# Splitting the first head's query and key weights inside the feed-forward part of a two-layer transformer kernel

## The diff under test

The halves of the first head's query and key weights, and its biases, are made in the front block, behind the hidden products of the third group. The buffers for the halves and biases, and their two semaphores, now belong to the whole program. Room for them comes from two places: the row of zeros in the front is now a part of a candidate buffer that is not yet in use, and the last layer keeps the upper half of its product matrix in the memory of the weight halves. The other heads' weights are split where they were, by the same instructions.

```diff
+@dataclass
+class HeadWeights:
+    raw: object
+    w_hi: object
+    w_lo: object
+    bias: object
+    raw_in: object
+    whi_done: object
+    wlo_done: object
+    MQKV = KT * DH
+    def upper(self, act, n):
+        act.wait_ge(self.raw_in, n * 16 + 16)
+        act.activation(self.w_hi[:, 0:2, :, :], self.raw[:, 0:2 * self.MQKV].rearrange(
+            "p (m k n) -> p m k n", m=2, k=KT), ACT.Copy).then_inc(self.whi_done, 1)
+    def biases(self, act):
+        act.activation(self.bias[:, :], self.raw[:, 3 * self.MQKV:RAW], ACT.Copy).then_inc(self.whi_done, 1)
+    def lower(self, pool, n):
+        pool.wait_ge(self.whi_done, n * 2 + 1)
+        pool.tensor_tensor(self.w_lo[:, 0:2, :, :],
+                           self.raw[:, 0:2 * self.MQKV].rearrange("p (m k n) -> p m k n", m=2, k=KT),
+                           self.w_hi[:, 0:2, :, :].bitcast(F32), ALU.subtract).then_inc(self.wlo_done, 1)
...
 def front_block(...)
-        zeros = sb("f_zeros", [P, VW])
+        zeros = cand[:, 1, 0:2, :].rearrange("p a b -> p (a b)")[:, 0:VW]
...
         # ScalarE
             for c in range(G):
                 for i in range(IT):
                     hidden(c, i)
+                if c == 2:
+                    head_w.upper(act, 0)
+                    head_w.biases(act)
...
         # GpSimd
             for c in range(G):
                 for i in range(IT):
                     hidden(c, i)
+                if c == 2:
+                    head_w.lower(pool, 0)
...
 def heads_block(...)
-        w_hi = sb("a_w_hi", [P, 2, KT, DH], F32R)
-        w_lo = sb("a_w_lo", [P, 2, KT, DH], F32R)
+        w_hi, w_lo, bias = head_w.w_hi, head_w.w_lo, head_w.bias
+        whi_done, wlo_done = head_w.whi_done, head_w.wlo_done
...
-            qk_hi_of(0)
-            bias_of()
             o_hi_of(0)
             slot(Unit(0, -1))
...
-            qkv_lo_of(0, 2, 1)
             o_lo_of(0)
             slot(Unit(0, -1))
...
 def back_block(...)
-        g_hi = sb("b_g_hi", [P, B, KT, D], F32R)
+        g_hi = halves[:, :, :, :, :].rearrange("p a b k n -> p (a b k n)").rearrange(
+            "p (b k n) -> p b k n", b=B, k=KT)
...
 def build(...)
+            halves = ahead.enter_context(nc.sbuf_tensor("a_halves", [P, 2, 2, KT, DH], F32R))
+            head_w = HeadWeights(
+                raw, halves[:, 0, :, :, :], halves[:, 1, :, :, :],
+                ahead_sb("a_bias", [P, 3]), raw_in,
+                *[ctx.enter_context(nc.semaphore("a_" + name)) for name in ("whi_done", "wlo_done")])
```

More of the change, by code:

```diff
@@ L192, in lower, with front_block @@
                               ALU.subtract).then_inc(self.tlo_done, 1)
-def front_block(nc, x, idx, lut, b_o, w_qkv, v_scr, ident_d, acc, xt_hi, xt_lo, ident, load_first_head):
+@dataclass
[19 more added lines that the diff above has]
+                           self.w_hi[:, 0:2, :, :].bitcast(F32), ALU.subtract).then_inc(self.wlo_done, 1)
+def front_block(nc, x, idx, lut, b_o, w_qkv, v_scr, ident_d, acc, xt_hi, xt_lo, ident, load_first_head,
+                head_w):
     G = 4
@@ L730, in heads_block @@
 def heads_block(nc, w_qkv, w_o, v_scr, acc, xt_hi, xt_lo, ident, raw, raw_o, cos, sin,
-                raw_in, raw_o_in, tables_in, load_last_layer, qk_hi0, norm2):
+                raw_in, raw_o_in, tables_in, load_last_layer, qk_hi0, norm2, head_w):
     QT = S // P
@@ L758, in sem @@
             return ctx.enter_context(nc.semaphore(name))
-        w_hi = sb("a_w_hi", [P, 2, KT, DH], F32R)
-        w_lo = sb("a_w_lo", [P, 2, KT, DH], F32R)
+        w_hi, w_lo, bias = head_w.w_hi, head_w.w_lo, head_w.bias
+        whi_done, wlo_done = head_w.whi_done, head_w.wlo_done
         wo_hi = sb("a_wo_hi", [P, D], F32R)
         wo_lo = sb("a_wo_lo", [P, D], F32R)
-        bias = sb("a_bias", [P, 3])
         rot_a = sb("a_rot_a", [P, 2, CH])
@@ L786, in heads_block @@
         banks = [ctx.enter_context(nc.psum_tensor(f"a_bank{i}", [P, CH], F32)) for i in range(4)]
-        whi_done = sem("a_whi_done")
-        wlo_done = sem("a_wlo_done")
         wohi_done = sem("a_wohi_done")
@@ L922, in _ @@
         def _(act):
[L923 to L930, removed]
             def o_hi_of(n):
@@ L941, in weights_qk_hi @@
                         act.wait_ge(proj_done, w.count(4, Q1 + 1))
-                        qk_hi_of(w.head(1))
+                        head_w.upper(act, w.head(1))
                 def next_bias(d):
@@ L1069, in _ @@
         def _(pool):
[L1070 to L1075, removed]
             def o_lo_of(n):
@@ L1085, in weights_qk_lo @@
                     if w.batch and w.exists() and w.has_head(1):
-                        qkv_lo_of(0, 2, w.head(1) * 2 + 1)
+                        head_w.lower(pool, w.head(1))
                 def weights_o_lo(d):
@@ L1407, in back_block @@
 def back_block(nc, w_fc_d, w_proj_d, cos_d, sin_d, out, acc, xt_hi, xt_lo, ident,
-               w_in, w_out, b_kv, b_out, gb, b_q, w_in_in, small_in, head_raw, head_raw_o, head_cos, head_sin, norm2):
+               w_in, w_out, b_kv, b_out, gb, b_q, w_in_in, small_in, head_raw, head_raw_o, head_cos, head_sin, norm2, halves):
     G = 4
@@ L2054, in load_first_head @@
                 sp.dma_start(sin[:, :], sin_t).then_inc(tables_in, 16)
-            front_block(nc, x, idx, lut, b_o, w_qkv, v_scr, ident_d, acc, xt_hi, xt_lo, ident, load_first_head)
+            front_block(nc, x, idx, lut, b_o, w_qkv, v_scr, ident_d, acc, xt_hi, xt_lo, ident, load_first_head,
+                        head_w)
             w_in_sb = ahead_sb("l_w_in", [P, KT, 3 * D])
@@ L2087, in build @@
             heads_block(nc, w_qkv, w_o, v_scr, acc, xt_hi, xt_lo, ident, raw, raw_o, cos, sin,
-                        raw_in, raw_o_in, tables_in, load_last_layer, qk_hi0, norm2)
+                        raw_in, raw_o_in, tables_in, load_last_layer, qk_hi0, norm2, head_w)
             back_block(nc, w_fc, w_proj, cos_r, sin_r, out, acc, xt_hi, xt_lo, ident,
                        w_in_sb, w_out_sb, b_kv_sb, b_out_sb, gb_sb, b_q_sb, w_in_in, small_in,
-                       raw, raw_o, cos, sin, norm2)
+                       raw, raw_o, cos, sin, norm2, halves)
 def kernel(**inputs):
```

## The computation

```python
x = L0_attn_resid_pre                       # (2, 1024, 256), float32
xn = _layernorm(x, axis=-1)
# attention, 16 heads of 128, per batch:
q = jnp.einsum('bpd,hde->bphe', xn, W_Q) + b_Q      # k, v alike
q = _apply_rotary(q, cos, sin)                      # k alike
scores = jnp.einsum('bqhd,bkhd->bhqk', q, k) / ATTN_SCALE
scores = jnp.where(causal, scores, 0)
max_v = jnp.max(jnp.abs(scores), axis=-1, keepdims=True)
attn_w = sgn * jnp.exp(sgn * scores - max_v)        # sgn = sign(scores)
attn = attn_w / (jnp.sum(jnp.abs(attn_w), axis=-1, keepdims=True) + 1e-06)
out = jnp.einsum('bqhd,hdm->bqm', jnp.einsum('bkhd,bhqk->bqhd', v, attn), W_O) + b_O
# feed-forward, weights looked up in a table of 16 values, inner size 688:
h = jax.nn.silu(gate) * up
ffn = _ghost_linear(h, down_idx, lut)
x = x + out + ffn
# layer 1: x = x + gated linear attention(layernorm(x)) + squared-relu products with ternary weights
```

## Baseline

| what | before |
|---|---|
| time, median of 3 | 1240.28 us (1239.68 to 1244.58) |
| time of the profiled execution | 1241.3 us |
| its span | 1239.6 us |
| TensorE matmul busy | 1174.7 us, 95% |
| VectorE busy | 976.3 us, 79% |
| ScalarE busy | 960.1 us, 77% |
| GpSimd busy | 929.4 us, 75% |
| mean granted TensorE clock | 0.969 |

### Profiler output for the unedited kernel

One profiled execution on the slowest core, in us unless ns is written; L12 is line 12 of the kernel. 1 busy time (PEld: TensorE's weight loads), 2 busy tenths in 40 slices (PEclk: granted clock), 3 DMA queues, 4 the chain that ended last, 5 costly groups with the idle time before them and its releaser, 6 DMA issues. The chain is left out here.

```text
span 1239.6 us, 21038 instructions
## 1 busy us (share of the span) xinstructions
PE 1174.7 (95%) x6434; PEld 982.1 (79%) x6434; DVE 976.3 (79%) x2082; ACT 960.1 (77%) x2036; POOL 929.4 (75%) x941
## 2 busy tenths in 40 slices
PE   6999899869999999999999999999999999878898
PEld 4778688657888888888888888888888888756788
DVE  6777312267999999999999999998998999688755
ACT  3788522248999999999999999999999999856422
POOL 1544422369999999999999999999999999735311
PEclk9999999978999999999999999999999999988879
DMA  6444200103011010110101101011010100001001
GB/s 215 160 172 160 103 1 1 30 1 99 9 44 35 18 52 5 48 35 18 51 2 52 34 19 44 9 52 35 18 40 13 52 22 18 18 1 61 1 18 51
DMA packets 56205, 56.36 MB, mean 45 GB/s; under 512 B 2976, under 2 KB 44320, under 8 KB 56096
## 3 DMA queue, kind: packets, MB, share of 16 engines
q1 hardware_dynamic: 55280, 54.42, 13.6%
q10 hardware_dynamic: 816, 0.60, 0.2%
HBM read 36.14 MB, written 18.87 MB: 44 GB/s over the span
## 5 line engine op out<-in xcount | busy, mean ns | idle before, releaser
L1108 POOL TENSOR_TENSOR a_g<-a_g,a_e 128x128 f32<-128x128 f32 (+7 forms) x256 | 361.6, 1428 | 5.3 <-ACT a_e L975 2.7
L1171 DVE CUSTOM_DVE_ANT_0 a_e<-a_scores,a_g 128x128 f32<-128x128 f32 (+7 forms) x256 | 189.8, 755 | 27.0 <-issue 13.3
L1200 DVE SCALAR_TENSOR_TENSOR a_rot_b<-a_bank,a_bias,a_sin 64x512 f32<-64x512 f32 x256 | 192.1, 750 | 3.7
L975 ACT ACTIVATE a_e<-a_e,a_nmax 128x128 f32<-128x128 f32 (+7 forms) x256 | 192.1, 778 | 0.0
L984 ACT ACTIVATE a_e<-a_g 128x128 f32<-128x128 f32 (+7 forms) x256 | 176.2, 688 | 13.1 <-POOL a_g L1108 12.8
L1337 PE MATMUL a_bank<-ident,a_g 128*128 128x128 f32 x1152 | 170.0, 275 | 10.1 <-DVE a_z_lo L1240 2.7
L966 ACT ACTIVATE a_g<-a_scores 128x128 f32<-128x128 f32 (+7 forms) x256 | 162.6, 650 | 17.3 <-PE a_scores L80 13.7
L1123 POOL TENSOR_TENSOR a_rot_a<-a_rot_a,a_rot_b 128x512 f32<-128x512 f32 x128 | 164.9, 1288 | 12.0 <-DVE a_rot_b L1200 11.9
L1337 PEld LDWEIGHTS a_bank<-ident,a_g 128*128 128x128 f32 x1152 | 136.3, 141 | 24.3 <-POOL a_g L1108 6.6
L1254 DVE SCALAR_TENSOR_TENSOR acc<-a_bank,a_rec,acc 128x256 f32<-128x256 f32 x256 | 106.5, 477 | 28.7 <-PE a_bank L1380 28.7
L78 PE MATMUL a_bank<-xt_hi,a_w_hi 128*128 128x512 f32 x256 | 108.3, 423 | 8.6 <-DVE a_rot_b L1200 5.0
(11 more groups left out here) (246 smaller groups left out, 3371.5 us busy)
## 6 DMA issues: line engine op xcount, KB each, us to landing
v_scr<-f_v_out SPq DMA_DIRECT2D x64, 256.0 KB, 2.4
a_v<-v_scr SPq DMA_DIRECT2D x32, 512.0 KB, 4.5
a_raw<-in_w_qkv SPq DMA_DIRECT2D x16, 385.5 KB, 3.2
acc<-in_x SPq DMA_DIRECT2D x4, 512.0 KB, 8.5
a_raw_o<-in_w_o SPq DMA_DIRECT2D x16, 128.0 KB, 2.0
out<-acc SPq DMA_DIRECT2D x8, 256.0 KB, 2.2
f_raw_v<-in_w_qkv SPq DMA_DIRECT2D x3, 518.0 KB, 4.6
f_idx<-in_idx SPq DMA_DIRECT2D x2, 688.0 KB, 10.9
```

Of the source, the lines that this page charges most:

```text
L975: act.activation(r, r, ACT.Exp, bias=nmax[:, w.batch, t:t + 1], scale=1.0).then_inc(exp_done, 1)
L1108: pool.tensor_tensor(a, a, e[:, t % 4, 0:(t + 1) * P], ALU.mult).then_inc(mult_done, 1)
L1171: dve.tensor_tensor_reduce(e[:, j % 4, 0:(j + 1) * P], scores[j % 2][:, score_columns(j)], g[:, j % 4, 0:(j + 1) * P], SCALE, 0.0, ALU.mul ...
L1200: last = dve.scalar_tensor_tensor(out=rot_b[b:b + 64, m % 2, :], in0=ps[a:a + 64, :], scalar=bias[a:a + 64, mat:mat + 1], in1=sin[a:a + 64 ...
```

## Timing with the edit

Run time stayed within half a per cent, down by 0.38%.

The changed kernel takes 1236.12 us, the median of 22 runs (1231.85 to 1242.70), against 1240.97 us for the kernel before (22 runs, 1238.24 to 1244.58). The ratio is 0.9962, with a 95% interval of 0.995 to 0.9974: 3 to 6 us less, about 0.4%. A second measurement, on another occasion, is among the experiments: 0.9972, 0.9956 to 0.9987, which is 2 to 5 us less.

A forecast was written before the change was run, and what follows sets the result against it. The prediction took the stretch between feed-forward part and heads to be bound by a serial chain, not throughput. Moving two operations out gave 1240.3 - 2.0 = 1238.3 us, with 1235.5 to 1241.0 in 8 cases of 10.

The forecast's parts named there:

- the seam is bound by a chain: Between feed-forward part and heads: addition, ScalarE rounding, GpSimd lower half and TensorE run serially, all engines but one idle.
- the two operations cost nothing in their new place: Behind the third group's hidden products: 0.63 and 1.26 us fit idle 8.60 us (ScalarE) and 10.13 us (GpSimd); charged nothing.
- TensorE would start about 2.0 us earlier: First projection of the heads: starts at 239.0 to 239.2 instead of 241.05, 1.85 to 2.05 us less.
- an earlier start shifts all the rest: Behind the seam: shortening its serial chain shifts the whole rest of the kernel.
- The clock: TensorE behind the seam: with less idle time the slow stretch may come later, shorter or not, up to 1.5 us either way.
- The way to the other side: Slower clock falls on more chained projections, or shifted tiles cost each pass of the heads loop: about 1242 us.

## Looking back

### Why the prediction was right in its main term and short in another

The main cause of the measured gain: the first head's query and key weights no longer have to be split between the last addition of the front and the first projection of the heads. That takes 2.0 us out of a serial chain, and with the shorter wait TensorE's clock stays up longer, which takes some 1.9 us out of the chained projections behind it (a projection is six matmuls whose result VectorE waits for). From the start of that addition to the first projection, the seam, it is 3.55 us in the three traces with the split in its old place and no work added, and 1.55 us in both traces of the changed kernel. From the first projection to the first score it is 14.3 us in the mean of the three (13.83, 14.54, 14.55) and 12.5 us in the mean of the two (11.97, 12.95). Together that makes 3.9 us. The kernel went from 1240.97 to 1236.12 us (ratio 0.995 to 0.9974, 3 to 6 us), and in a second measurement the ratio was 0.9956 to 0.9987 (2 to 5 us).

The forecast was 1240.3 - 2.0 = 1238.3 us. Its base, the median of three runs, was 0.7 us below the median of 22, so what it foretold is 2.0 us less, and 4.9 were measured. The measured time lies inside the stated 1235.5 to 1241.0 us, 0.6 us from its lower end.

- That the seam is bound by a chain: right. With only the buffers moved and the split back in its old place, the kernel took 1242.28 us, a ratio of 1.0004 to the kernel before (0.9992 to 1.0016), and the seam was 3.55 us again.
- That the two operations cost nothing in their new place: right. They take 0.6 us of ScalarE's and 1.3 us of GpSimd's idle time while TensorE makes down products, 7.99 and 8.85 us of it are left, and from the second group's addition to the fourth's, with both operations in between, it is 50.7 us before and after.
- That TensorE would start about 2.0 us earlier, with about 1.6 us of idle time: right. 2.00 us was measured, and 1.59 us of idle time.
- That an earlier start shifts all the rest: right. The thirteen passes of the loop between the second and the fifteenth weight load take 674.9 to 675.7 us in every trace of the two kernels. With the pair of operations made twice, the seam grew by 2.0 us and the time by 1.7 to 3.8 us.
- The clock: the term that was mis-sized. It was said to be worth up to 1.5 us either way, and entered the sum as zero. It was worth about 1.9 us one way (1.86 between the first two traces). In the trace of the kernel before the slow matmuls already lay inside the chain: the first projection took 2.31 us from its first matmul to the rotation behind it and the second 2.94 us (245.79 to 248.73), where the changed kernel's take 1.73 and 1.67 us (239.75 to 241.42). So it had little to lose by a shift and more to gain: the worst trace, with both projections slow, is 0.7 us longer there (14.55 against 13.83 us), the best 1.9 us shorter (11.97). An estimate in hindsight from these traces is 2.0 us for the operations and 1 to 2 us for the clock, about 1237 us.
- The way to the other side, 1242 us by a slower clock on more of the projections or by dearer passes of the loop: neither happened. The stretch got shorter, and the passes take what they took.

That the clock has a part of its own is shown by the kernel before with thirteen unused matmuls added in TensorE's wait. The seam stayed at 3.59 us, but the stretch to the first score fell to 12.89 us, and the granted clock over 11 executions was 0.9715 on average, against 0.9684 over 35 of the kernel before and 0.9711 over 12 of the changed one on the same occasion. Its time, a ratio of 0.9989 (0.9978 to 1.0), is too close to 1 to show a gain by itself. In the four traces with a long idle wait the clock falls in the first projection or ahead of it, and in the four with a short or filled wait in the second projection or later. Filling the last 1.6 us of wait in the changed kernel as well brought nothing (ratio 0.998, 0.9967 to 0.9993, beside 0.9972 for the changed kernel in the same measurement).

The Trainium skill, "TensorE: Matmul & The Clock Gate", Part 1 on the clock gate, says that the array runs at 1.2 GHz by default and that activity releases it to 2.4 GHz, and that how many slow matmuls a kernel sees depends on the execution. The traces agree on the two levels and on the dependence: matmuls of 512 columns start 0.43 us apart at the lower and 0.23 us at the upper, and the changed kernel had none of the heads' first 24 matmuls slow in one execution (granted clock 1.00 from the addition to the first score) and eight in another (0.88). For the upper level the same page, in the section "Wait — 56ns, not 53.3ns?", has 215.7 ns from start to start; the 0.23 us here is a little more, and the measurement decides.

What stays open. The first two profiled executions differ by 9.5 us, of which the seam and the stretch to the first score explain 3.9. The 3.45 us in the front and 2.50 us in the back are those executions' own: the 3.45 us are there before the first of the moved operations runs (the first group's addition starts at 161.46 us before and 158.01 us after), and another trace of the changed kernel has its last addition at 237.51 us, as the kernel before, and the longest back of the two kernels, 125.06 us. It isn't settled why the runs of the changed kernel spread more (1231.85 to 1242.70 us) than those of the kernel before (1238.24 to 1244.58); the kernel with the buffers moved alone (1238.98 to 1245.71) and the one with thirteen matmuls added (1234.80 to 1242.76) spread more too. Nor is it settled whether the 1.0 us between the 3.9 us of the stages and the 4.9 us of the medians is anything but this spread; the second measurement had 3.5 us between the medians. And it is not shown what decides where in the projections the clock falls, only that it falls later behind a short or filled wait.

### What to carry to other kernels

At a seam between two stages, list what the first matmul of the next stage waits for, and whatever of that has its inputs early, make in an idle gap of the stage before; behind the seam here, which feeds a steady loop, the whole head start was kept. If TensorE stands idle in that wait and slow matmuls sit on the chain behind it, as here, count the clock on the side of the gain, and size it by comparing those matmuls with the same ones in a stretch at the upper level. Don't read a gain of a few microseconds from two profiled executions: cut both traces at the same instructions and keep only the stages that differ in every trace.

### What the runs showed of the hardware

- The clock fell without one long pause. In the second trace of the changed kernel it falls at about 243.5 us, in the middle of a projection, after pauses of 1.59 and 2.53 us with six matmuls between them; with the first of these pauses filled down to 0.44 us it fell at the same place in the second projection, at 246.0 us.
- The back, with the same 594 matmuls, takes 120.2 and 125.1 us in two executions of one kernel, at a granted clock of 0.87 and 0.84.
- Two microseconds of wait at one place were worth 3.9 us by the stages when taken away (3 to 6 us in time) and 2.0 us when added (1.7 to 3.8 us in time): where most of the matmuls right behind it ran at the lower clock already, more waiting cost little beyond itself.
